# The softmax sums of an attention stage, inverted on 128 partitions by VectorE in place of one partition by ScalarE

## The edit

The copy of a finished unit now takes 65 rows, the row of sums among them. SyncE spreads that row (512 floats) by a transfer within SBUF to 128 partitions of 4 floats (`rs`), VectorE takes the reciprocal of the 128 x 4 tile (`rr`), and SyncE stores it to DRAM from 128 partitions; the read back with broadcast is as it was. Ln and Exp(-x) leave ScalarE. The reciprocal stands 8 slots after a unit's last values in place of 2, the product 19 slots after in place of 13, and there are four `stg` buffers in place of three. `ps_at` is free for the next unit after VectorE's copy alone.

```diff
-    stg = [sb(f"stg{i}", [64, 512], F32, 21504 + 2048 * i) for i in range(3)]
+    stg = [sb(f"stg{i}", [65, 512], F32, 21504 + 2048 * i if i < 3 else 210048)
+           for i in range(4)]
+    rs = [sb(f"rs{i}", [128, 4], F32, 32096 + 32 * i) for i in range(2)]
+    rr = [sb(f"rr{i}", [128, 4], F32, 32160 + 32 * i) for i in range(2)]
...
-    rr = sb("rr", [128, 512], F32, 210048)
...
-    AT_LN = {U_LAST[u] + LAG + 1: u for u in range(64)}
-    AT_RE = {U_LAST[u] + LAG + 2: u for u in range(64)}
-    AT_MU = {U_LAST[u] + LAG + 13: u for u in range(64)}
+    AT_EV = {U_LAST[u] + LAG + 1: u for u in range(64)}
+    AT_RC = {U_LAST[u] + LAG + 8: u for u in range(64)}
+    AT_MU = {U_LAST[u] + LAG + 19: u for u in range(64)}
...
# SyncE
-        for u in range(64):
-            e.wait_ge(a_re, u + 1)
-            e.dma_start(out=d_rec[u:u + 1, :], in_=rr[32 * (u % 4):32 * (u % 4) + 1, :]
+        for n in sorted({**AT_EV, **AT_RC}):
+            if n in AT_EV:
+                u = AT_EV[n]
+                e.wait_ge(v_ev, u + 1)
+                if u >= 2:
+                    e.wait_ge(v_rc, u - 1)
+                e.dma_start(out=rs[u % 2][:],
+                            in_=stg[u % 4][64:65, :].rearrange("o (p c) -> o p c", c=4)
+                            ).then_inc(s_d1[u % 2], 16)
+            if n not in AT_RC:
+                continue
+            u = AT_RC[n]
+            e.wait_ge(v_rc, u + 1)
+            e.dma_start(out=d_rec[u, :].rearrange("(p c) -> p c", c=4), in_=rr[u % 2][:]
                         ).then_inc(s_d2, 16)
...
# TensorE, ahead of a unit's first values and of the first turn
-                e.wait_ge(a_ln, u - 1)
...
# VectorE
-                if u >= 3:
-                    e.wait_ge(v_at, u - 2)
-                e.tensor_copy(stg[u % 3][:], ps_at[u % 2][0:64, :]).then_inc(v_ev, 1)
+                if u >= 4:
+                    e.wait_ge(v_at, u - 3)
+                    e.wait_ge(s_d1[u % 2], 16 * (u // 2 - 1))
+                e.tensor_copy(stg[u % 4][:], ps_at[u % 2][0:65, :]).then_inc(v_ev, 1)
+            if n in AT_RC:
+                u = AT_RC[n]
+                e.wait_ge(s_d1[u % 2], 16 * (u // 2 + 1))
+                if u >= 2:
+                    e.wait_ge(s_d2, 16 * (u - 1))
+                e.reciprocal(rr[u % 2][:], rs[u % 2][:]).then_inc(v_rc, 1)
...
# ScalarE
-            if n in AT_LN:
-                u = AT_LN[n]
-                e.wait_ge(p_pv, U_LAST[u] + 1)
-                if u >= 4:
-                    e.wait_ge(s_d2, 16 * (u - 3))
-                row = rr[32 * (u % 4):32 * (u % 4) + 1, :]
-                e.activation(out=row, in_=ps_at[u % 2][64:65, :], func=AF.Ln).then_inc(a_ln, 1)
-            if n in AT_RE:
-                u = AT_RE[n]
-                e.wait_ge(a_ln, u + 1)
-                row = rr[32 * (u % 4):32 * (u % 4) + 1, :]
-                e.activation(out=row, in_=row, func=AF.Exp, scale=-1.0).then_inc(a_re, 1)
```

More of the change, by code:

```diff
@@ L198, in build_program @@
     s_tk = sem("s_tk")
+    s_d1 = sems("s_d1", 2)
     s_d2 = sem("s_d2")
@@ L239, in build_program @@
     p_pv = sem("p_pv")
-    a_ln = sem("a_ln")
-    a_re = sem("a_re")
+    v_rc = sem("v_rc")
     v_ev = sem("v_ev")
@@ L354, in sync_program @@
         e.wait_ge(p_pv, NS)
-        e.wait_ge(a_re, 64)
         e.dma_start(out=xw[0][:], in_=d_x[0:128, :]).then_inc(s_xw[0], 16)
@@ L684, in turn @@
                 e.wait_ge(v_ev, 64)
-                e.wait_ge(a_ln, 64)
             for i in range(4):
@@ L979, in vector_program @@
                 e.tensor_mul(attn[hp][64 * a:64 * a + 64, 512 * G:512 * G + 512],
-                             stg[u % 3][:], rb[u % 2][:]).then_inc(v_at, 1)
+                             stg[u % 4][0:64, :], rb[u % 2][:]).then_inc(v_at, 1)
             if n == 2 * PER:
@@ L1105, in scalar_program @@
         e.wait_ge(v_rt, 1)
[L1106 to L1116, removed]
-                e.wait_ge(p_pv, U_LAST[u] + 1)
-                if u >= 4:
-                    e.wait_ge(s_d2, 16 * (u - 3))
-                row = rr[32 * (u % 4):32 * (u % 4) + 1, :]
-                e.activation(out=row, in_=ps_at[u % 2][64:65, :], func=AF.Ln).then_inc(a_ln, 1)
-            if n in AT_RE:
-                u = AT_RE[n]
-                e.wait_ge(a_ln, u + 1)
-                row = rr[32 * (u % 4):32 * (u % 4) + 1, :]
-                e.activation(out=row, in_=row, func=AF.Exp, scale=-1.0).then_inc(a_re, 1)
+        for n in range(NS):
+            w, _ = width(n)
+            e.wait_ge(p_s, n + 1)
+            if n >= 4:
+                e.wait_ge(p_pv, n - 3)
+            e.activation(out=pt[n % 4][:, 0:2 * w].rearrange("p (j c) -> p j c", j=2),
+                         in_=ps_s[n % 2][:].rearrange("p (j c) -> p j c", j=2)[:, :, 0:w],
+                         func=AF.Exp, scale=SCALE).then_inc(a_exp, 1)
         def silu(b, f):
```

## The computation

```python
xn = _layernorm(x)
# attention: 16 heads of 64 + 32 rotary columns, 4096 positions
scores = jnp.clip(jnp.einsum('bhqd,bhkd->bhqk', q, k), -CLAMP, CLAMP)
scores = jnp.where(causal, scores, -jnp.inf)
weights = jax.nn.softmax(scores / jnp.sqrt(d_qk), axis=-1)
attn = jnp.einsum('bhqk,bhkd->bhqd', weights, v)
attn_out = jnp.einsum('bso,do->bsd', attn, W_O)
# ffn
shared = silu(xf @ Ws1) * (xf @ Ws3) @ Ws2
h = silu(jnp.einsum('td,edf->tef', xf, We1)) * jnp.einsum('td,edf->tef', xf, We3)
routed = jnp.einsum('tef,efd,te->td', h, We2, w)      # w: gates of the top 2
x = x + attn_out + (shared + routed) / 3
```

## Baseline

| | |
|---|---|
| time, median of 3 runs | 2678.87 us (2655.72 to 2706.8) |
| the profiled execution, its own time | 2626.35 us |
| its span on the slowest core (core 6) | 2624.8 us |
| TensorE matmul busy | 2184.2 us (83%) |
| ScalarE busy | 941.3 us (36%) |
| VectorE busy | 910.7 us (35%) |
| chain that ended last | PE 43%, DMA 21% (of it `wb<-we` 15%), issue 12% |
| first and last copy of `ps_at` to `stg` | 344.0 and 1054.6 us from the start |
| first and last `wb<-we` issued | 35.8 and 1559.7 us from the start |

### Profiler output for the unedited kernel

The page is one execution under the profiler, slowest core; times in us unless marked ns, Lnnn a source line. Parts: engine busy times, 40 slices in busy tenths (PEclk is TensorE's granted clock), DMA queues, the critical chain, the costliest instruction groups (busy, mean ns, idle before and its releaser), DMA issues.

```text
span 2624.8 us, 36384 instructions; the slowest of 8 cores (2505.1 to 2624.8 us)
## 1 busy us (share of the span) xinstructions
PE 2184.2 (83%) x11058; PEld 1050.5 (40%) x11274; DVE 910.7 (35%) x1978; ACT 941.3 (36%) x1271; POOL 718.9 (27%) x806
## 2 busy tenths in 40 slices
PE   6879588888888888299999907888888888889897
PEld 5534233333333333144444403443434444444443
DVE  4554176667667765022222201111111111111111
ACT  4435278888888889000010000111111111111111
POOL 0000500000000002000000015555555555555553
PEclk7999799999999999699999959999999999999999
DMA  8973256566556556976666656447262535526100
GB/s 190 178 160 72 44 90 99 90 100 92 93 98 101 88 88 119 185 132 127 124 135 115 114 90 207 132 120 216 34 211 32 213 67 186 194 58 222 23 9 1
DMA packets 135847, 304.99 MB, mean 116 GB/s; under 512 B 70702, under 2 KB 71214, under 8 KB 121200
## 3 DMA queue, kind: packets, MB, share of 16 engines
q0 software_dynamic: 109408, 247.88, 47.2%
q1 hardware_dynamic: 23952, 50.57, 7.0%
q10 hardware_dynamic: 2304, 4.20, 0.4%
HBM read 784.39 MB, written 133.90 MB: 350 GB/s over the span
## 4 chain that ended last, share of the span: by engine, by line
PE 43%; DMA 21%; issue 12%; another core or an unknown queue 10%; ACT 8%; DVE 4%; ACTq 0%; DVEq 0%; POOL 0%; SPq 0%; POOLq 0%
DMA wb<-we 15%; PE ps_s L643 8%; PE ps_h L667 7%; PE ps_y L723 6%; PE ps_at L611 6%; PE ps_h L674 6%; ACT pt L1112 6%; DMA ring<-wb,widx 4%; DMA x_t<-x_perm 3%; PE ps_m L514 2%; PE ps_b L594 2%; PE ps_b L588 2%; PE ps_b L570 1%; PE ps_at L570 1%
## 5 line engine op out<-in xcount | busy, mean ns | idle before, releaser
L1133 ACT ACTIVATE sil<-ps_h 128x512 bf16<-128x512 f32 x220 | 131.6, 598 | 1272.6 <-PE ps_h L667 918.7
L482 POOL DMA_INDIRECT ring<-wb,widx x468 | 465.7, 995 | 443.7 <-PE ps_y L723 259.5
L1112 ACT ACTIVATE pt<-ps_s 128x1024 bf16<-128x1024 f32 (+3 forms) x640 | 543.8, 894 | 90.0 <-PE ps_s L643 77.4
L723 PE MATMUL ps_y<-ring,ht 128*128 128x512 bf16 x1709 | 428.5, 394 | 111.5 <-DVE ht L1007 89.3
L391 POOL DMA_DIRECT2D wb<-we x192 | 101.2, 527 | 1364.6 <-DMA wb<-we 894.3
L667 PE MATMUL ps_h<-ring,x_tr 128*128 128x512 bf16 x1723 | 428.1, 391 | 29.3 <-DMA ring<-wb,widx 15.1
L674 PE MATMUL ps_h<-ring,x_tr 128*128 128x512 bf16 x1719 | 414.6, 382 | 17.3 <-DMA ring<-ws 7.8
L643 PE MATMUL ps_s<-qb,kb 128*128 128x512 bf16 (+3 forms) x1242 | 330.7, 345 | 97.4 <-ACT pt L1112 81.8
L1001 DVE TENSOR_TENSOR hb<-ps_h,sil 128x512 bf16<-128x512 f32 x156 | 107.9, 692 | 719.3 <-PE ps_h L674 314.9
L611 PE MATMUL ps_at<-pt,v_all 128*65 128x512 bf16 (+3 forms) x1280 | 338.6, 347 | 3.2 <-DVE pt L956 3.0
L723 PEld LDWEIGHTS ps_y<-ring,ht 128*128 128x128 bf16 x1760 | 168.2, 100 | 295.7 <-issue 131.1
(11 more groups left out here) (124 smaller groups left out, 1565.7 us busy)
## 6 DMA issues: line engine op xcount, KB each, us to landing
wb<-we POOLq DMA_DIRECT2D x192, 512.0 KB, 6.2
x_t<-x_perm SPq DMA_DIRECT2D x32, 512.0 KB, 7.9
ring<-ws POOLq DMA_DIRECT2D x12, 1024.0 KB
rb<-recs SPq DMA_DIRECT2D x64, 128.0 KB, 4.4
xw<-x_perm SPq DMA_DIRECT2D x16, 512.0 KB, 6.6
out<-xw SPq DMA_DIRECT2D x16, 512.0 KB, 4.3
ring<-wb,widx POOLq DMA_INDIRECT x468
xn_rows<-xnb ACTq DMA_DIRECT2D x16, 256.0 KB, 11.3
```

The costliest lines, as they stand in the source:

```text
L482: e.indirect_dma_start(out=ring[q][:], out_offset=None, in_=d_wb[q], in_offset=bass.IndirectOffsetOnAxis(ap=widx[:, j:j + 1], axis=0), bou ...
L723: t = e.matmul(ps_y[hf][:, :], ht[b % 2][f][:, 128 * i:128 * i + 128], ring[q2][:, c0:c0 + 512], start=(b >= OWN and f == 0 and i == 0), s ...
L1112: e.activation(out=pt[n % 4][:, 0:2 * w].rearrange("p (j c) -> p j c", j=2), in_=ps_s[n % 2][:].rearrange("p (j c) -> p j c", j=2)[:, :, 0:w],
L1133: e.activation(out=sil[f % 2][:], in_=ps_h1[f % 2][:, :], func=AF.Silu).then_inc(a_sil, 1)
```

## Forecast, written ahead of the run

The prediction took GpSimd's casts, issued one behind the other, to set the end. 15 us lost to added packets less 5 us from earlier loads made it about 10 us slower: 2688 us, range 2650 to 2725 us.

## Measured

The kernel now needs 7.5% more time.

The kernel with the change takes 2886.08 us in the median of 4 runs (2847.09 to 2925.06), the kernel before 2667.3 us beside it (2648.61 to 2706.8). The ratio is 1.0745, with a 95% interval of 1.0589 to 1.0900: slower, and far outside the range forecast.

A forecast was written before the change was run, and what follows sets the result against it.

The forecast's parts named there:

- 15 us for the added packets: GpSimd's chain of casts: a quarter of an estimated 60 us of added DMA transfer time was expected on it, 15 us.
- 5 us back from a shorter attention: Shared expert's last three loads, waiting for attention's end: can move by at most 17 us, yielding about 5 us.
- the price of the packets: SyncE's queue: 0.12 us a packet, 64 x 256 packets giving 124 us of all 16 engines as upper bound.
- A second step: End of the kernel: set by GpSimd's serial casts, not TensorE; attention's end moves only three loads, at most 17 us.
- Attention 30 to 60 us earlier by a lighter ScalarE: Attention: two functions of 591 and 630 ns per unit leave ScalarE, 78 us, so attention alone ends 30 to 60 us earlier.

## Looking back

### Why the prediction was wrong

It forecast 2688 us, about 10 us more than the kernel before (15 us for the added packets, 5 us back from a shorter attention), and put slower by over 2% at 0.12. The kernel took 2886.08 us against 2667.3 us, a ratio of 1.0745.

- **The main cause of the measured outcome** is the store of each unit's inverted row to DRAM from 128 partitions, 16 bytes from each. Added alone to the kernel before, with no one waiting for a store just issued, it makes the kernel 5.9% slower (ratio 1.0589, 1.0482 to 1.0696). The spread of the row within SBUF, added alone with as many packets of the same size, adds 0.4% (ratio 1.0038). With the row in 16 pieces of 128 bytes in place of 128 of 16, every transfer and wait kept, the loss is gone. Beside the stores a cast, one of GpSimd's transfers that turn the routed experts' weights into bfloat16, lands in 8.1 to 8.5 us in place of 6.0 to 6.2, and the 105 casts of attention, which go out one behind the other, take 912 us in the change in place of 697 us. The profiled span grew by 220 us.
- **The step that failed** is the price of the packets. The prediction took 0.12 us a packet, the average of SyncE's queue at mostly 2 KB, got 124 us of all 16 engines as an upper bound, halved it and let a quarter, 15 us, reach the casts. In the change the casts took 215 us longer, more than the bound; beside the stores alone they took 866 us, against 722 us beside the spreads alone on the same chip, so 144 us are the stores' by themselves. A packet's own busy time is not what it costs. The added packets hardly showed in their own queue: its share went from 6.0% to 7.1% in 500 to 1000 us. They showed in the packets of the other queue, which went from 0.38 to 0.47 us each. A bound by own time is no bound where the damage is done to a neighbour.
- The same step took spreads and stores as alike. They are not: 0.4% for one, 5.9% for the other. The Trainium skill, in "DMA: Bandwidth & Descriptors", section "Why small descriptors are slow (HBM only)", says that transfers within SBUF are spared the penalty of small descriptors; the 0.4% of the spreads alone agrees with it. The same page, section "Specifications", says that below 512 bytes the DMA engines read, modify and write. That would fit the stores of 16 bytes, but 16 stores of 128 bytes per unit, also below that size, left the casts at 5.9 us. Being below that size does not decide by itself, and no run here shows what the engines do inside.
- **A second step failed in part:** the prediction made the end a matter of the casts, with attention able to move it by 17 us at most. In the change the 105th cast did go out last, 219.7 us later, and the span was 220.5 us longer. But which comes last is a race with little between the two. Before, the last three weight loads behind the casts still waited 5.9 us for attention's end. With the row in 16 pieces they waited 52.5 us for it, and with VectorE inverting the row where it lies, 115.4 us. The two also pull at each other: 37 of the 105 casts of the change were held back until TensorE reached a step, and with all transfers kept but none just issued waited for, TensorE waited 119.5 us for weights that are loaded behind casts. Slower casts met at most those 5.9 us of slack, which is why the loss was so plain.
- **Attention 30 to 60 us earlier by a lighter ScalarE** did not come. ScalarE did lose 76 us, but with the row in 16 pieces, where the stores no longer hurt, attention's copies still spanned 773 us against 711 us. The prediction had overlooked that the reciprocal stands in VectorE's program order and that SyncE lets spread and store follow one another: VectorE waited 79.6 us for the spread there, and 142 us in the change itself, where TensorE waited 117 us for VectorE in turn. What a shorter attention would have brought, 5 us by the prediction, no run shows, as none had one.
- **What the serial hops cost beyond the slower casts** is small in the time and not settled. With all transfers kept but none just issued waited for, the ratio was 1.0640 (1.0531 to 1.0748), against 1.0745 (1.0589 to 1.0900) with the waits; the intervals overlap. The two losses hide one another. In the change the chain of waits runs through the hops until 1219 us and only then through casts; attention made its last copy at 1231 us and its last product at 1252 us, and its last cast went out at 1252 us. That the casts alone bring most of the loss is shown by the runs in which nobody waits; that the hops alone would is not shown. The hops too were long by their pieces: in 16 pieces they took 4.8 and 3.2 us in place of 6.5 and 6.2.

### What to carry to other kernels

Look at what else is on the DMA engines before cutting a transfer into small pieces, and ask where the pieces land: 128 stores of 16 bytes to DRAM every 13 us or so lengthened the landing of the transfers beside them from 6.0 to 8.5 us, while 128 moves of the same size within SBUF left it at 6.2 us. Where a chain of transfers, one outstanding at a time, ends last or nearly so, its landing time is the number to protect, and before time saved on an engine is counted as a gain, look how long the end still waits for that engine (5.9 us in this kernel). A result that comes back over DMA should not be waited for in the program order of an engine that feeds all the others, unless the slots until then are longer than the landing time under load.

### What the runs showed of the hardware

- Stores of 16 bytes from 128 partitions to DRAM, 64 of them over some 800 us and 131 KB in all, lengthened the packets of another queue from 0.38 to 0.49 us (share of the engines' time x 500 us x 16 / packets). Moves of 16 bytes from one partition to 128 within SBUF left them at 0.38 us. Whether it is their shortness or their number is open, as the variant of 16 stores of 128 bytes changed both.
- A reciprocal on VectorE goes by the numbers in a partition and is dear: 3354 ns for 1 x 512 out of PSUM, 333 ns for 16 x 32 and 178 ns for 128 x 4 out of SBUF. Between the last two that is 155 / 28 = 5.5 ns a number; ScalarE's Ln and Exp of the same row took 591 and 630 ns.
- TensorE's granted clock was 1.00 from 500 to 1000 us before and 0.89 after. After, TensorE had waits for VectorE of up to 17.4 us and spent part of that time at the lower of its two levels (1.2 GHz against 2.4 GHz). In 700 to 780 us its matmuls of values with 512 columns took 434 ns in the mean in place of 378 ns.
